# Moving the PSUM evictions of the attention stage from VectorE to ScalarE in a fused attention and feed-forward kernel

## The chip, the cores and the metric

The kernel runs on the 8 cores of one Trainium2 chip. Each core works on its own 4 of the 32 sequences and runs the same program on them. The metric is the device time of one execution in microseconds, taken on the slowest core.

## The reference

A layer of windowed attention is followed by a feed-forward layer with ternary weights. Each is wrapped in a layer norm before and one after, and added to its input. One sequence has 2048 tokens of 1024 numbers.

```python
x = x + _layernorm(attn(_layernorm(x), Wq, Wk, Wv, Wo))
x = x + _layernorm(ffn(_layernorm(x), w_gate, w_up, w_down))

# attn: 16 heads of 64
q, k, v = proj(Wq), proj(Wk), proj(Wv)
scores = einsum('bnsd,bntd->bnst', q, k) * 64 ** -0.5
mask = |s - t| <= 128, and token 0 sees and is seen by all
out = einsum('bnst,bntd->bnsd', softmax(where(mask, scores, -inf)), v)
return einsum('bsh,oh->bso', out, Wo)

# ffn: activations quantised to 8 bits per row, weights to -1, 0, 1
gate = silu(_bitlinear(x, w_gate))
return _bitlinear(gate * _bitlinear(x, w_up), w_down)
```

## The kernel before

The program has two stages. `phase_A` does the attention for all 4 sequences and, in small units between its blocks, prepares the feed-forward weights. `phase_B` does the feed-forward. The change touches `phase_A` only.

**The order is written by hand.** One walk over the program (`Walk`) is executed once for each engine. At each step the walk counts semaphores for all engines, and emits the instruction only if the step belongs to the engine whose turn it is (`self.R`: "t" TensorE, "v" VectorE, "s" ScalarE, "g" GpSimd, "q" SyncE). So every engine has its instructions in the order of the walk, and `if self.R == "v"` against `if self.R == "s"` decides which engine a step goes to. Waits are `self.w(semaphore, count)`. Each engine works in order: an instruction that waits holds up all behind it. VectorE and ScalarE also go through `ChainEng` (line 50), which makes each instruction wait for the one before it on the same engine; all their instructions therefore have line 71 in the profile, and are told apart by the names of their tiles.

**The attention.** A sequence is cut into 16 tiles of 128 tokens, and 4 tiles make a group. For each of the 16 groups (4 sequences of 4):

- `a1_stage0123` (line 439) loads the tiles to `xt` and takes the layer norm's statistics on VectorE; Ln and Exp on ScalarE make the reciprocal deviation (`statsA`), VectorE normalises `xt`. This is done ahead, for the next group, between the blocks of the present one: for one tile after a block in most groups, for two in the first group of a sequence, for none after the last two blocks of its last group.
- `a1_stage4` (line 495) takes each tile: TensorE transposes it into PSUM PC and PD (line 515), an engine copies these to `xhT4`, TensorE multiplies by Wq into PE and PF (line 546) and by Wv into PA (line 578), and the results are copied to `QTr` (times 0.125) and `Vt`.
- `k_group` (line 599) makes K for the 4 tiles in 8 products (line 609), copied from PE and PF to `KT`.
- Then come the blocks of queries that the group has made possible: 2, 4, 4 and 6 for the four groups of a sequence, 64 in all. `a2_heads` (line 626) goes through 16 heads: scores to PC or PD (line 665), Exp on ScalarE to `Asb`, the mask on VectorE, the product with `Vt` to PE or PF (line 704), the division by the row sum to `AO` on VectorE. Then `AO` is transposed to PC and PD (line 804), copied to `AOT`, and multiplied by Wo into PA or PB (line 831).
- `a2_epi` (line 845) is the epilogue of a block: ScalarE copies the product to `proj`, squares it and makes the layer norm's statistics (`statsB`), VectorE makes `ysb` and `x1sl`, ScalarE issues the write to `x1d`. It is done one block late: in the walk it comes behind `a2_heads` of the next block. At the end of a sequence the last one is done at once.

**The weights of the feed-forward** are prepared in units (`prep_units`, line 415), two after `k_group` and three after each block, what is left at the end. For each of three matrices there are 32 units "p1" (VectorE sums absolute values: `babs`, `sabs`), one for the mean, then 32 units "p2a" (VectorE makes `c1s` and `c2s`) and 32 "p2b" (TensorE transposes them, lines 385 and 388, ScalarE copies to `wtst`, SyncE stores), p2a and p2b in turn. SyncE loads `wld` for p1 and p2a into two buffers; it also works in order, so a load stands behind the store of a unit before it.

The order of the walk around a block, from `phase_A`:

```python
                ctx = self.a2_heads(s_, qb)
                if pend is not None:
                    self.a2_epi(pend)
                pend = ctx
                if idx + 1 < len(groups) and subs[qbi]:
                    self.a1_stage0123(*groups[idx + 1], sub=subs[qbi])
                self.run_prep_units(3)
```

Of the kernel before, what the change touches and what calls it, by code (L numbers as in the profile page):

```python
# [11 lines left out]
AF = mybir.ActivationFunctionType  # L12
ALU = mybir.AluOpType
# [31 lines left out]
def qslot(tg):  # L45
    return 5 if tg == 0 else tg % 5
# [45 lines left out]
class Walk:  # L92
# [405 lines left out]
    def a1_stage4(self, s_, g):  # L498
        h = self.h
        tiles = [4 * g + t for t in range(4)]  # L500
        for t4, tg in enumerate(tiles):
            i1 = 16 * s_ + tg + 1
            ts4 = t4
            kxh = i1
            for grp in range(2):
                pool = "PC" if (self.t["trgrp"] % 2 == 0) else "PD"
                self.tick("trgrp")
                kf = self.tick("f" + pool)
                if self.R == "t":
                    self.w("vXH", kxh)  # L510
                    self.pfill(pool, kf)
                    last = None
                    for j in range(4):
                        hcj = 4 * grp + j
                        last = self.e.matmul(
                            h.psum[pool][:, 128 * j:128 * (j + 1)],
                            h.xt[t4][:, 128 * hcj:128 * (hcj + 1)],
                            h.Ib[:], start=True, stop=True)
                    self.inc(last, "f" + pool, 1)
                ke = self.tick("e" + pool)  # L520
                if self.R == "v":
                    self.w("f" + pool, kf)
                    dst = h.xhT4.rearrange("p (kc t c) -> p kc t c",
                                           t=4, c=128)[:, 4 * grp:4 * grp + 4,
                                                       ts4, :]
                    i = self.e.tensor_copy(dst, h.psum[pool][:].rearrange(
                        "p (j o) -> p j o", o=128))
                    self.inc(i, "e" + pool, 1)
            self.cap(("xtfree", i1))
            exht = (self.t["ePC"], self.t["ePD"])  # L530
            for og in range(2):
                pool = "PE" if (self.t["qkgrp"] % 2 == 0) else "PF"
                self.tick("qkgrp")
                kf = self.tick("f" + pool)
                if self.R == "t":
                    self.w("ePC", exht[0])
                    self.w("ePD", exht[1])
                    if i1 == 1 and og == 0:
                        self.w("ePC", self.caps["wt_done"][0])
                        self.w("ePD", self.caps["wt_done"][1])  # L540
                    self.pfill(pool, kf)
                    last = None
                    for oc4 in range(4):
                        oc = 4 * og + oc4
                        for kc in range(HC):
                            last = self.e.matmul(  # L546
                                h.psum[pool][:, 128 * oc4:128 * (oc4 + 1)],
                                h.wqT[:, H * kc + 128 * oc:
                                      H * kc + 128 * (oc + 1)],
                                h.xhT4[:, 512 * kc + 128 * ts4:  # L550
                                       512 * kc + 128 * (ts4 + 1)],
                                start=(kc == 0), stop=(kc == HC - 1))
                    self.inc(last, "f" + pool, 1)
                ke = self.tick("e" + pool)
                if self.R == "v":
                    self.w("f" + pool, kf)
                    if og == 0 and tg >= 6:
                        wp, wv = self.caps[("a2fpa", 16 * s_ + tg - 5)]
                        self.w("f" + wp, wv)
                    if og == 0 and tg == 0 and s_ > 0:  # L560
                        wp, wv = self.caps[("a2fpa", 16 * s_)]
                        self.w("f" + wp, wv)
                    dst = h.QTr.rearrange("p (hc r c) -> p hc r c",
                                          r=6, c=128)[
                        :, 4 * og:4 * og + 4, qslot(tg), :]
                    i = self.e.tensor_scalar(
                        dst,
                        h.psum[pool][:].rearrange("p (o c) -> p o c", c=128),
                        0.125, None, ALU.mult)
                    self.inc(i, "e" + pool, 1)  # L570
            kfA = self.tick("fPA")
            self.caps[("a1fpa", i1)] = kfA
            if self.R == "t":
                self.pfill("PA", kfA)
                last = None
                for half in range(2):
                    for kc in range(HC):
                        last = self.e.matmul(
                            h.psum["PA"][:, 512 * half:512 * (half + 1)],
                            h.xhT4[:, 512 * kc + 128 * ts4:  # L580
                                   512 * kc + 128 * (ts4 + 1)],
                            h.wvT[:, H * kc + 512 * half:
                                  H * kc + 512 * (half + 1)],
                            start=(kc == 0), stop=(kc == HC - 1))
                self.inc(last, "fPA", 1)
            keA = self.tick("ePA")
            self.caps[("a1epa", i1)] = keA
            if self.R == "v":
                self.w("fPA", kfA)
                if tg == 0 and s_ > 0:  # L590
                    wp, wv = self.caps[("a2fpa", 16 * s_)]
                    self.w("f" + wp, wv)
                dst = h.Vt[:, 1040 * tg:1040 * (tg + 1)].rearrange(
                    "p (hh c) -> p hh c", c=65)[:, :, 0:64]
                i = self.e.tensor_copy(dst, h.psum["PA"][:].rearrange(
                    "p (hh c) -> p hh c", c=64))
                self.inc(i, "ePA", 1)

    def k_group(self, s_, g):
        h = self.h  # L600
        for oc in range(HC):
            pool = "PE" if (self.t["qkgrp"] % 2 == 0) else "PF"
            self.tick("qkgrp")
            kf = self.tick("f" + pool)
            if self.R == "t":
                self.pfill(pool, kf)
                last = None
                for kc in range(HC):
                    last = self.e.matmul(
                        h.psum[pool][:],  # L610
                        h.wkT[:, H * kc + 128 * oc:H * kc + 128 * (oc + 1)],
                        h.xhT4[:, 512 * kc:512 * (kc + 1)],
                        start=(kc == 0), stop=(kc == HC - 1))
                self.inc(last, "f" + pool, 1)
            ke = self.tick("e" + pool)
            if self.R == "v":
                self.w("f" + pool, kf)
                if oc == 0 and g == 0 and s_ > 0:
                    wp, wv = self.caps[("a2fpa", 16 * s_)]
                    self.w("f" + wp, wv)  # L620
                dst = h.KT[:, S * oc + 512 * g:S * oc + 512 * (g + 1)]
                i = self.e.tensor_copy(dst, h.psum[pool][:])
                self.inc(i, "e" + pool, 1)
        self.caps[("kgrp", s_, g)] = (self.t["ePE"], self.t["ePF"])

    def a2_heads(self, s_, qb):
        h = self.h
# [165 lines left out]
        for grp in range(2):  # L793
            pool = "PC" if (self.t["trgrp"] % 2 == 0) else "PD"
# [12 lines left out]
                        start=True, stop=True)  # L807
                self.inc(last, "f" + pool, 1)
            ke = self.tick("e" + pool)
            if self.R == "v":  # L810
                self.w("f" + pool, kf)
                if grp == 0 and i2 > 1:
                    wp, wv = self.caps[("a2wo", i2 - 1)]
                    self.w("f" + wp, wv)
                i = self.e.tensor_copy(h.AOT[:, 512 * grp:512 * (grp + 1)],
                                       h.psum[pool][:])
                self.inc(i, "e" + pool, 1)
        eaot = (self.t["ePC"], self.t["ePD"])
        wopool = "PA" if (i2 % 2 == 1) else "PBa"
# [815 lines left out]
```

How the kernel before makes its waits and increments, by code:

```python
    def _settle_and_wait(self):  # L77
        wk, p = self.wk, self.pend
        if p is None:
            return
        rec = wk._edge_of.get(id(p))
        if rec is not None and rec[0] is p:
            edge = rec[1:]
        else:
            self.cnt += 1
            p.then_inc(wk.h.sems[self.ser], 1)
            edge = (self.ser, self.cnt)
            wk._edge_of[id(p)] = (p, self.ser, self.cnt)
        self.raw.wait_ge(wk.h.sems[edge[0]], edge[1])
# [20 lines left out]
    def inc(self, instr, sem, n=1):  # L110
        assert instr is not getattr(self, "_last", None), f"double inc {sem}"
        instr.then_inc(self.h.sems[sem], n)
        self._last = instr
        if n == 1:
            self._edge_of[id(instr)] = (instr, sem, self.t[sem])
        else:
            self._edge_of[id(instr)] = (instr, sem, -1)
        return instr
# [1 line left out]
    def w(self, sem, val):  # L120
        if val > 0:
            self.e.wait_ge(self.h.sems[sem], val)
# [40 lines left out]
            def gq(instr):  # L163
                _k[0] += 1
                instr.then_inc(h.sems["gser"], 1)
                g.wait_ge(h.sems["gser"], _k[0])
```

## Time and profile before

| | us |
|---|---|
| Timed runs, median of 2 (lowest, highest) | 7859.47 (7838.73, 7880.2) |
| The profiled execution | 7841.3 |
| Its span on the slowest core (core 6) | 7839.4 |
| Spans of the 8 cores | 7804.7 to 7839.4 |

The profile is one execution, on the slowest core. Its span runs from the first to the last instruction, 1.9 us less than the time of that execution. The timeline gives for every instruction its start, its duration and, in brackets, how long its engine had been idle before it and what it had waited for. PE is TensorE, PEld its weight loads, DVE VectorE, ACT ScalarE, POOL GpSimd, SPq and ACTq the instructions by which SyncE and ScalarE issue DMAs. "x4" behind a row is a number of instructions told as one. The granted clock of TensorE is a share of 2.4 GHz.

### The profile page before, as it was taken

How to read it: one execution, taken by the hardware profiler on the slowest of the kernel's cores; microseconds unless marked ns; L12 is line 12 of the kernel's file. 1: busy time of each engine (PE TensorE's matmuls, PEld its weight loads, DVE VectorE, ACT ScalarE, POOL GpSimd, SP SyncE). 2: the span in 40 equal slices, each digit the busy share in tenths (PEclk: the TensorE clock that was granted, in tenths of full speed). 3: DMA queues.
4: the chain of work that ended last, by engine and by line, in shares of the span. 5: the costliest groups of instructions: out<-in, count | busy, mean ns of one | idle time of the engine just before them, and what ended most of it. 6: DMA issues, size and time to landing. Idle time of an engine off the chain costs nothing. (4 is left out here: it accounts for less than half of the span.)

```text
span 7839.4 us, 119946 instructions; the slowest of 8 cores (7804.7 to 7839.4 us)
## 1 busy us (share of the span) xinstructions
PE 5394.6 (69%) x34145; PEld 2940.4 (38%) x34578; DVE 3724.2 (48%) x8559; ACT 2567.9 (33%) x3840; POOL 92.9 (1%) x184
## 2 busy tenths in 40 slices
PE   2655676665666666666627878878877877887887
PEld 2333343443433344333323333333333333333333
DVE  4555545455554454545533444444444444444443
ACT  0223332234322351322412333333333333333333
POOL 1000000000000000000000000000000000000000
PEclk9766666665666657666558889989988988998898
DMA  3111111112111111111163223222222222222321
GB/s 104 33 49 48 44 31 33 41 37 59 37 45 33 37 39 36 37 40 50 57 186 111 91 80 100 88 74 95 88 80 91 85 87 84 92 89 76 100 88 58
DMA packets 450184, 536.24 MB, mean 68 GB/s; under 512 B 112672, under 2 KB 374816, under 8 KB 448544
## 3 DMA queue, kind: packets, MB, share of 16 engines
q1 hardware_dynamic: 407552, 427.86, 18.1%
q0 software_dynamic: 18432, 33.56, 2.8%
q10 hardware_dynamic: 23584, 67.12, 2.3%
q8 instruction: 324, 5.31, 0.3%
q14 instruction: 292, 2.39, 0.1%
HBM read 486.54 MB, written 75.50 MB: 72 GB/s over the span
## 5 line engine op out<-in xcount | busy, mean ns | idle before, releaser
L1396 PE MATMUL PA<-wd_sb,hqT 128*128 128x512 bf16 x3969 | 1032.9, 410 | 12.5 <-issue 7.5
L71 ACT ACTIVATE Asb<-PC,cm 128x512 bf16<-128x512 f32 x608 | 417.7, 687 | 1159.6 <-PE PC L665 1147.6
L1396 PEld LDWEIGHTS PA<-wd_sb,hqT 128*128 128x128 bf16 x4096 | 417.5, 105 | 477.4 <-issue 121.0
L1291 PE MATMUL PC<-I,uh 128*128 128x128 f16 x1024 | 119.1, 251 | 662.4 <-ACT hqT L71 660.1
L704 PE MATMUL PE<-Vt,Asb 128*128 128x65 bf16 x1920 | 181.5, 236 | 545.0 <-DVE Asb L71 540.4
L1166 PE MATMUL PE<-wgsl,xqT 128*128 128x512 bf16 x1984 | 478.4, 381 | 50.8 <-DMA wd_sb<-wdTd 37.1
L71 ACT ACTIVATE Asb<-PD,cm 128x512 bf16<-128x512 f32 x608 | 417.7, 687 | 245.2 <-PE PD L665 215.1
L71 DVE TENSOR_TENSOR Asb<-Asb,M_MID 128x512 bf16<-128x512 bf16 x832 | 353.9, 425 | 279.1 <-ACT Asb L71 239.4
L1174 PE MATMUL PB<-wu_sb,xqT 128*128 128x512 bf16 x2046 | 483.6, 379 | 0.1
L1166 PE MATMUL PB<-wgsl,xqT 128*128 128x512 bf16 x1984 | 480.4, 379 | 3.3
L1174 PE MATMUL PF<-wu_sb,xqT 128*128 128x512 bf16 x2016 | 478.7, 380 | 1.7
L71 DVE SCALAR_TENSOR_TENSOR Hb<-gs_sb,statsC,PF 128x512 bf16<-128x512 bf16 x256 | 191.3, 747 | 579.6 <-PE PF L1174 466.4
L71 DVE SCALAR_TENSOR_TENSOR Hb<-gs_sb,statsC,PB 128x512 bf16<-128x512 bf16 x256 | 191.3, 747 | 509.6 <-PE PB L1174 408.8
L665 PE MATMUL PC<-QTr,KT 64*128 64x128 bf16 x2432 | 343.4, 290 | 102.5 <-ACT wtst L71 56.6
L71 ACT ACTIVATE gs_sb<-PE,czero,statsC 128x512 bf16<-128x512 f32 x256 | 199.0, 777 | 583.2 <-PE PE L1166 497.5
L71 ACT ACTIVATE gs_sb<-PB,czero,statsC 128x512 bf16<-128x512 f32 x256 | 198.9, 777 | 577.4 <-PE PB L1166 508.2
L665 PE MATMUL PD<-QTr,KT 64*128 64x128 bf16 x2432 | 346.0, 291 | 54.0 <-ACT Asb L71 11.0
L71 DVE TENSOR_REDUCE hpart<-Hb 128x1 f32<-128x512 bf16 x512 | 351.2, 686 | 53.5 <-DVE Hb L71 0.5
L71 ACT ACT_TABLE_LOAD x128 | 164.2, 1283 | 642.6 <-PE PE L1166 228.2
L704 PEld LDWEIGHTS PE<-Vt,Asb 128*128 128x128 bf16 x1920 | 117.5, 118 | 655.1 <-issue 655.1
L1291 PEld LDWEIGHTS PC<-I,uh 128*128 128x128 f16 x1024 | 87.3, 111 | 728.7 <-issue 692.4
L546 PE MATMUL PE<-xhT,wqT 128*128 128x128 bf16 x2048 | 169.5, 259 | 254.5 <-DVE xhT L71 254.5
(187 smaller groups left out, 8152.5 us busy)
## 6 DMA issues: line engine op xcount, KB each, us to landing
wgsl<-wgTd SPq DMA_DIRECT2D x256, 1024.0 KB, 5.5
wld<-wg SPq DMA_DIRECT2D x64, 512.0 KB, 4.0
wld<-wu SPq DMA_DIRECT2D x64, 512.0 KB, 4.1
wld<-wd SPq DMA_DIRECT2D x64, 512.0 KB, 4.6
y<-out_sb ACTq DMA_DIRECT2D x64, 512.0 KB, 2.8
xt<-x POOLq DMA_DIRECT2D x64, 256.0 KB, 4.9
xr<-x POOLq DMA_DIRECT2D x64, 256.0 KB, 4.3
x1d<-x1sl ACTq DMA_DIRECT2D x64, 256.0 KB, 2.0
```

The lines of the kernel that those rows point to most:

```text
L71: instr = real(*a, **k)
L546: last = self.e.matmul(h.psum[pool][:, 128 * oc4:128 * (oc4 + 1)], h.wqT[:, H * kc + 128 * oc: H * kc + 128 * (oc + 1)], h.xhT4[:, 512 * k ...
L665: last = self.e.matmul(h.psum[pool][:, 128 * j:128 * (j + 1)], kslice, qslice, start=True, stop=True)
L704: last = self.e.matmul(h.psum[pool][:, 0:65], h.Asb[:, acol:acol + 128], h.Vt[:, 1040 * kb + 65 * hh:1040 * kb + 65 * (hh + 1)], start=(ki ...
L1166: last = self.e.matmul(self.ppsum(gp), h.xqT[i][:, 128 * kc:128 * (kc + 1)], h.wgsl[(kwg - 1) % 2][:, 512 * kc:512 * (kc + 1)], start=(kc ...
L1174: last = self.e.matmul(self.ppsum(up), h.xqT[i][:, 128 * kc:128 * (kc + 1)], h.wu_sb[:, INNER * kc + 512 * icb: INNER * kc + 512 * (icb + 1)],
L1291: last = self.e.matmul(ps[:, 128 * j:128 * (j + 1)], h.uh[:, 128 * icj:128 * (icj + 1)], h.I16[:], start=True, stop=True)
L1396: last = self.e.matmul(h.psum[pooldown][:, 512 * half:512 * (half + 1)], h.hqT[sl2][:, 128 * j:128 * (j + 1)], h.wd_sb[:, 1024 * icj + 512 ...
```

## The change

Five kinds of evictions of PSUM in `phase_A` go from VectorE to ScalarE: `xhT4`, `QTr`, `Vt`, `KT` and `AOT`, in all 576 instructions (`QTr` and `xhT4` have two each per tile, `KT` eight per group, `AOT` two per block). Four of the five places in the code are copies, `tensor_copy` before and `copy` now; `QTr`, a multiplication by 0.125 before, is now an ACTIVATE with the function Identity, scale 0.125 and the bias tile `czero`. The semaphores that they wait for and raise are the same, and so is their place in the walk.

```diff
@@ -518,12 +518,12 @@
-                if self.R == "v":
+                if self.R == "s":
                     self.w("f" + pool, kf)
                     dst = h.xhT4.rearrange("p (kc t c) -> p kc t c",
                                            t=4, c=128)[:, 4 * grp:4 * grp + 4,
                                                        ts4, :]
-                    i = self.e.tensor_copy(dst, h.psum[pool][:].rearrange(
+                    i = self.e.copy(dst, h.psum[pool][:].rearrange(
                         "p (j o) -> p j o", o=128))
...
@@ -563,10 +563,10 @@
-                    i = self.e.tensor_scalar(
+                    i = self.e.activation(
                         dst,
                         h.psum[pool][:].rearrange("p (o c) -> p o c", c=128),
-                        0.125, None, ALU.mult)
+                        AF.Identity, scale=0.125, bias=h.czero[:])
...
@@ -585,14 +585,14 @@
-            if self.R == "v":
+            if self.R == "s":
                 self.w("fPA", kfA)
...
-                i = self.e.tensor_copy(dst, h.psum["PA"][:].rearrange(
+                i = self.e.copy(dst, h.psum["PA"][:].rearrange(
                     "p (hh c) -> p hh c", c=64))
...
@@ -613,13 +613,13 @@
-            if self.R == "v":
+            if self.R == "s":
                 self.w("f" + pool, kf)
...
-                i = self.e.tensor_copy(dst, h.psum[pool][:])
+                i = self.e.copy(dst, h.psum[pool][:])
...
@@ -807,13 +807,13 @@
-            if self.R == "v":
+            if self.R == "s":
                 self.w("f" + pool, kf)
                 if grp == 0 and i2 > 1:
                     wp, wv = self.caps[("a2wo", i2 - 1)]
                     self.w("f" + wp, wv)
-                i = self.e.tensor_copy(h.AOT[:, 512 * grp:512 * (grp + 1)],
-                                       h.psum[pool][:])
+                i = self.e.copy(h.AOT[:, 512 * grp:512 * (grp + 1)],
+                                h.psum[pool][:])
```

The order on TensorE is the same in both kernels. On ScalarE, at the end of a block in the middle of a group (PC and PD hold first the scores of the last two heads, then the transposed AO; proj is the first step of the epilogue of the block before):

```order
 L71 ACTIVATE Asb<-PC,cm 128x512
 L71 ACTIVATE Asb<-PD,cm 128x512
+L71 CAST AOT<-PC 128x512
+L71 CAST AOT<-PD 128x512
 L71 ACTIVATE proj,statsB<-PB,czero 128x1024
 L71 ACTIVATE ysb,statsB<-proj 128x1024
```

The two copies have come in between the last Exp of the block and the epilogue. On VectorE, at the same kind of place:

```order
 L71 RECIPROCAL statsB<-PF 128x1
 L71 TENSOR_SCALAR AO<-PF,statsB 128x64
-L71 CAST AOT<-PC 128x512
-L71 CAST AOT<-PD 128x512
 L71 TENSOR_SCALAR ysb<-proj,statsB 128x1024
 L71 TENSOR_TENSOR x1sl<-xr,ysb 128x1024
```

There ysb now follows the last AO directly. On VectorE, where the last block of a group is followed by the projections of the next group's first tile (c1s and c2s are the last weight unit in between):

```order
 L71 TENSOR_SCALAR c1s<-wld,wsb 128x1024
 L71 TENSOR_SCALAR c2s<-wld,wsb 128x1024
-L71 CAST xhT<-PC 128x4x128
-L71 CAST xhT<-PD 128x4x128
-L71 TENSOR_SCALAR QTr<-PE 128x4x128
-L71 TENSOR_SCALAR QTr<-PF 128x4x128
-L71 CAST Vt<-PA 128x16x64
```

These five, and the same for the other three tiles and the eight of KT, have left VectorE there; on ScalarE they stand behind Ln and Exp of the statistics and the wtst copies of the weight units.

## Rows read from the trace of the kernel before

**Rows 1.** The page, its line of the engines: busy us (share of span) xinstructions

```profile
PE 5394.6 (69%) x34145; PEld 2940.4 (38%) x34578; DVE 3724.2 (48%) x8559; ACT 2567.9 (33%) x3840; POOL 92.9 (1%) x184
```

**Rows 2.** Windows: busy of PE, PEld, DVE, ACT, POOL; clock, DMA share, GB/s

```profile
0.00:4100.00 4100.00, 2448.39 (x19602) 1541.14 (x19746) 2090.15 (x5027) 1243.10 (x2182) 92.90 (x184) 0.67 0.20 50
1204.00:1216.00 12.00, 7.24 (x63) 4.37 (x60) 7.44 (x27) 6.78 (x11) 0.00 (x0) 0.50 0.01 1
```

**Rows 3.** Groups by line: count, busy us, mean ns, idle us before, releasers

```profile
L546 PE MATMUL PE<-xhT,wqT 128*128 128x128 bf16 x2048 | 169.5, 259 | 254.5 <-DVE xhT L71 254.5
L704 PE MATMUL PE<-Vt,Asb 128*128 128x65 bf16 x1920 | 181.5, 236 | 545.0 <-DVE Asb L71 540.4
L71 DVE TENSOR_SCALAR c1s<-wld,wsb 128x1024 bf16<-128x1024 f32 x96 | 72.3, 753 | 345.5 <-DMA wld<-wu 120.7 <-DMA wld<-wd 101.3 <-DMA wld<-wg 86.9
L71 DVE CAST xhT<-PD 128x512 bf16<-128x512 f32 x64 | 44.3, 692 | 6.8 <-DVE xhT L71 0.3
L71 DVE CAST Vt<-PA 128x1024 bf16<-128x1024 f32 x64 | 78.5, 1227 | 177.1 <-PE PA L578 177.1
L71 DVE CAST KT<-PF 128x512 bf16<-128x512 f32 x64 | 44.3, 692 | 65.7 <-PE PF L609 65.7
L71 ACT ACTIVATE wtst<-PD 128x512 bf16<-128x512 f32 x96 | 57.3, 597 | 11.5 <-PE PD L388 4.0 <-ACT wtst L71 0.7
L71 ACT ACTIVATE Asb<-PC,cm 128x512 bf16<-128x512 f32 x608 | 417.7, 687 | 1159.6 <-PE PC L665 1147.6
L71 ACT ACTIVATE gs_sb<-PE,czero,statsC 128x512 bf16<-128x512 f32 x256 | 199.0, 777 | 583.2 <-PE PE L1166 497.5
L71 ACT ACTIVATE proj<-PB,czero 128x1024 bf16<-128x1024 f32 x32 | 35.6, 1114 | 15.0 <-PE PB L831 12.2
```

**Rows 4.** Timeline, end of a middle block with babs and statistics behind it

```profile
468.11 1.11 ACT L71 ACTIVATE proj<-PB,czero 128x1024 bf16<-128x1024 f32 x1
...
471.85 0.69 DVE L71 CAST AOT<-PD 128x512 bf16<-128x512 f32 x1
...
473.09 0.55 DVE L71 TENSOR_SCALAR ysb<-proj,statsB 128x1024 bf16<-128x1024 bf16 x1 [0.55 <-ACT statsB L71]
...
484.71 1.22 DVE L71 TENSOR_REDUCE babs<-wld 128x1 f32<-128x1024 f32 x1 [1.92 <-DMA wld<-wg]
...
486.30 0.95 DVE L71 TENSOR_TENSOR Asb<-Asb,M_MID 128x512 bf16<-128x512 bf16 x2
```

**Rows 5.** Timeline, a middle block where weights are quantised

```profile
919.71 0.20 ACT L71 ACTIVATE statsA<-statsA 128x1 f32<-128x1 f32 x1
...
921.02 0.60 ACT L71 ACTIVATE wtst<-PD 128x512 bf16<-128x512 f32 x1
...
922.16 0.63 SPq L352 DMA_DIRECT2D wld<-wg  x1
...
927.41 0.75 DVE L71 TENSOR_SCALAR c1s<-wld,wsb 128x1024 bf16<-128x1024 f32 x1 [5.04 <-DMA wld<-wg]
```

**Rows 6.** Timeline, from one steady tile of the projections to the next

```profile
1258.42 1.23 DVE L71 CAST Vt<-PA 128x1024 bf16<-128x1024 f32 x1 [2.76 <-PE PA L578]
...
1261.49 1.95 PE L546 MATMUL PE<-xhT,wqT 128*128 128x128 bf16 x32 [2.79 <-DVE xhT L71]
```

**Rows 7.** Timeline, start of a group, one wtst copy before it

```profile
2602.07 0.60 ACT L71 ACTIVATE wtst<-PD 128x512 bf16<-128x512 f32 x1
...
2611.61 1.65 PE L546 MATMUL PE<-xhT,wqT 128*128 128x128 bf16 x14 [8.42 <-DVE xhT L71]
```

**Rows 8.** Timeline, start of a group, a second pair of wtst copies before it

```profile
1683.17 0.60 ACT L71 ACTIVATE wtst<-PD 128x512 bf16<-128x512 f32 x1
...
1687.90 2.40 PE L546 MATMUL PE<-xhT,wqT 128*128 128x128 bf16 x21 [3.40 <-DVE xhT L71]
```

**Rows 9.** Timeline, first exp and first masks behind the K products

```profile
586.46 0.69 ACT L71 ACTIVATE Asb<-PC,cm 128x512 bf16<-128x512 f32 x1 [68.47 <-PE PC L665]
...
588.90 0.96 DVE L71 TENSOR_TENSOR Asb<-Asb,M_MID 128x512 bf16<-128x512 bf16 x2
```

More of the change, by code:

```diff
@@ L809, in a2_heads @@
             ke = self.tick("e" + pool)
-            if self.R == "v":
+            if self.R == "s":
                 self.w("f" + pool, kf)
```

## The prediction

> **What bounds the kernel now.** I read the page's engine line first [rows 1]: TensorE (PE) is busy 69% of the span, VectorE (DVE) 48%, ScalarE (ACT) 33%. An average over two stages says little, so the windows came next [rows 2]: the attention stage, which the change touches, takes the first 4,100 us of the span, with PE busy 60%, DVE 51% and ACT 30% of it, at a mean granted clock of 0.67. During the heads the clock is at 0.50 already, the lower level of 1.2 GHz, so a longer wait ahead of them cannot slow them that way. No engine is full there. The stage is a chain of hand-overs between engines that each work strictly in order. Then the groups by line [rows 3]: PE waits 254.5 us for the DVE copies of xhT before its 64 Q products, and 540.4 us for masks on Asb before A*V products. DVE in turn waits 345.5 us before c1s, almost all for the DMA of wld. Last the timeline, block by block, to see which wait ends last.
>
> A block of 128 queries that is followed by another ("mid" block, 48 of 64) looks the same everywhere. Take the one that ends at 472.5 [rows 4]. ACT starts the epilogue of the block before it (proj) at 468.11, as soon as its last exp is done, while PE and DVE still finish the heads. DVE makes the AOT copies until 472.54, and its ysb, which needs the epilogue's last result, starts 0.55 us later, at 473.09. From there DVE never rests except for data: x1sl, the statistics of one tile of the next group, xt, three weight tiles (babs; the third waits 1.92 us for its load), and the first mask at 486.30, whose row has no idle time: its data were there, DVE was not free. So from AOT to the first mask the block is bound by DVE's own row of work, and whatever starts ysb later starts the mask later. Where weights are being quantised [rows 5], the same chain goes through ACT, SP and a DMA: Exp of the statistics ends at 919.91, wtst is copied until 921.62, SP then stores it and issues the next load at 922.16, and c1s starts when it lands, at 927.41, after 5.04 us of idle time.
>
> **The change part by part.** 576 evictions leave DVE for ACT: 128 xhT, 128 QTr, 64 Vt, 128 KT, 128 AOT. PE's order is the same.
>
> Price of one. DVE takes 692 ns for 128x512 and 1227 ns for 128x1024 [rows 3]. ACT has never run this CAST. Its nearest rows are wtst, a plain copy of 128x512 from PSUM, at 597 ns, exp with a bias tile at 687, and at the dear end gs_sb at 777, where scale and bias are both tiles. For 128x1024 I add the step from 687 (512 columns) to 1114 (proj, 1024 columns), 427 ns, to 597: 1.02 us. I take the 597 row, since wtst is the same work; the bounds are 597 and 777. The Trainium skill (ScalarE: Activation LUTs, "What ACT_TABLE_LOAD costs") gives 186 ns + 0.833 ns per column for immediate operands, 612 ns here; the row says 597, and with 612 the sum would be about 3 us larger. [...] So the price of the copies does not speak against the change; their place in the queue does.
>
> 1. *AOT now stands ahead of the epilogue on ACT.* The copies end 2 x (692-597) = 0.19 us earlier. But proj, which ran at 468.11, now starts after them. From proj to ysb is 473.09 - 468.11 = 4.98 us. New ysb: 472.54 - 0.19 + 0.09 + 4.98 = 477.42, where 473.09 stood: 4.33 us later; with the mean over the blocks, ysb at AOT end + 0.50, it is 4.38. DVE has nothing else it may do in that time, since ysb is next in its order. Queued behind it on ACT are the x1d write, the statistics' Ln and Exp, wtst and the next exps.
>  - Mid blocks with babs and statistics: 14 x 4.38 = 61.3 us.
>  - Mid blocks with babs and no statistics, as the last ones: 6 x 4.38 = 26.3 us.
>  - Mid blocks with c1s and statistics: here wtst must wait for the Exp, which moves from 919.91 to 924.3. In before wtst often waited for PE instead: its first copy starts 6.84 us after AOT on the mean of the 22 (6.1 to 7.5), and now at 10.75. 22 x 3.91 = 86.0 us.
>  - Two mid blocks with c1s and no statistics, and four with no epilogue pending: the Wo products, about 5.5 us long, cover the epilogue. 6 x -0.2 = -1.2 us.
>  - The last block of all: +1.6 us, since a load that is waited for anyway takes the rest.
>  Sum 174.0 us.
>
> 2. *Steady tiles of the projection stage.* For tiles 2 to 4 of each of 16 groups PE idles 2.80 us between V and Q [rows 6]: DVE evicts Vt, then xhT twice. On ACT 0.20 + 2 x 0.095 = 0.39 us less: 48 x -0.39 = -18.7 us.
>
> 3. *First tiles.* 254.5 - 48 x 2.80 = 120 us of idle time, in 16 places. xhT no longer stands behind babs and c1s in DVE's order, but it now stands behind the delayed Exp and wtst on ACT. In the place at 2611.61 [rows 7] the last wtst copy ends at 2602.67; it will end at 2607.05, two copies and 0.15 us later PE starts, at 2608.5 instead of 2611.6: -3.1 us. Four such places (-3.1, -3.0, -5.6, -3.9) give -15.6; four with babs, worked in the same way from their Exp (-3.3, -4.6, -4.0, -3.9), -15.8. Where a second wtst stands last [rows 8], it ends at 1683.77, now 4.1 us later, and PE starts at 1689.4 instead of 1687.9: three such places +4.9, one at the start of quantising +4.0. Three ends of a sequence, where ACT also waits for x1sl before the x1d write: +4.0 together. The very first: -0.2. Sum -18.7 us.
>
> 4. *After the K products.* KT and QTr are covered on either engine: each KT copy on DVE had waited for PE [rows 3], which takes about 1.73 us per product. In six groups DVE did two babs after the last KT and before the first mask, at 588.90 [rows 9], though its exp had ended at 587.15. It can do them during the projections now, and the mask starts with its exp: 6 x -1.7 = -10.2 us.
>
> The feed-forward stage is the same code. Sum: 174.0 - 18.7 - 18.7 - 10.2 = +126.4 us. The profiled execution took 7841.3 us (span 7839.4); 7841.3 + 126.4 = 7968 us. The median of the two timed runs was 18 us above the profiled one, so a median might read up to 7986.
>
> Bounds: evictions at 777 add 0.18 us to each copy on the path: 48 x 0.54 + 64 x 0.36 + 16 x 0.36 = 55 us, 8022. At 687, half of that, 7995. A cheaper end than 597 has no row. The 86.0 is the term with the longest chain; if it were nothing, 7882.
>
> **The rivals.**
> - *A: the evictions are dearer on ACT than the wtst row.* For it: xhT, Vt and QTr are written in pieces (4x128, 16x64), which no ACT row shows, and Vt with gaps. Against: DVE takes the same 692 ns for pieces and for one run [rows 3]. At 777 it gives 8022.
> - *B: DVE's relief wins (the other side).* DVE idles 345.5 us before c1s for DMAs. If the loads came at the same time as before, ysb and the statistics could slide into that idle time in mid blocks, and only the gains would stay: -18.7 - 18.7 - 10.2, and -0.2 for 48 mid blocks, -57 us, 7784. It decides where a wait for wld of over 4.4 us stands behind ysb and the load's issue does not move. Against: rows 5 show that SP issues the load 0.5 us after the store that waits for wtst, which moves too; in babs blocks the third load is issued only when the first babs is done.
> - *C: only the quantising blocks absorb the delay*, through earlier loads, now that DVE frees wld sooner in the projections: 7968 - 86 = 7882.
>
> **How the numbers follow.** Forecast 0.70 (own range 7930 to 8010: +-10% on the 174, and the median's 18), A 0.14, C 0.09, B 0.07. The time is the forecast's, 7968. The range, 7870 to 8040, reaches C below and A above and leaves out B. This kernel's measurement tells about 2%, 157 us, from no change: the line is at 7998. The forecast crosses it with about 0.10 of its 0.70, A with about 0.12: slower 0.22. Faster by over 2% needs more than all the gains, 0.03. Within 2%: 0.75.
>
> **What would show it.** In the changed profile DVE's idle time before ysb, waiting for ACT statsB, should grow from under 1 us to about 5 us in 60 blocks; proj should start just after AOT; PE's wait before the first Asb product in a mid block grows by about 4 us; the wait before Q falls from 2.80 to about 2.4 us in steady tiles, and L546's total from 254.5 to about 217; ACT CAST should read about 597 ns. The second window, from the feed-forward's start, keeps its length. The prediction is wrong if mid blocks keep their period of 39 to 41 us, or if ACT CAST reads over 690 ns.

## The result: 1.45% slower, and the profile after

| | us |
|---|---|
| Kernel before, median of 10 runs of that comparison (lowest, highest) | 7883.57 (7835.2, 7969.27) |
| Changed kernel, median of 11 runs (lowest, highest) | 8040.26 (7943.31, 8111.39) |
| Ratio (95% interval) | 1.0145 (1.009 to 1.020) |

In many executions of every kernel here the cores of one die or of both run at a lower granted clock and take longer; such runs are left out of the ratios, so 1.0145 is smaller than what the two medians give. The fastest executions, 7943.3 against 7835.2, are 108 us apart. Forecast were +126 us. Both lie within the 2% that this measurement tells from no change, but the interval leaves out 1: the loss is small and real.

A steadier measure than the whole time is the start of the feed-forward, the first weight load of L1166 on a core: all that the change touches lies before it. On core 6 of the kernel before and then of the changed one (behind the durations in ns stand its first and last start in the window asked for):

```profile
L1166 PEld LDWEIGHTS PE<-wgsl,xqT x225: 95/98/151, 4134.5 to 4499.9; 128*128 128x128 bf16 x113
```
```profile
L1166 PEld LDWEIGHTS PE<-wgsl,xqT x168: 95/98/152, 4244.4 to 4496.3; 128*128 128x128 bf16 x168
```

The attention stage is 109.9 us longer. The windows of the changed kernel, same core, cut there (busy us of PE, PEld, DVE, ACT, POOL; clock):

```profile
0.00:4244.00 4244.00, 2440.37 (x19602) 1534.08 (x19746) 1657.16 (x4451) 1621.82 (x2758) 92.00 (x184) 0.67 0.20 51
4244.00:7900.00 3656.00, 2915.48 (x14423) 1384.95 (x14710) 1626.88 (x3516) 1310.35 (x1639) 0.00 (x0) 0.90 0.28 87
```

Against [rows 2], DVE is busy 433 us less in the stage and ACT 379 us more, and the stage is longer all the same. The mean clock is 0.67 in both. The page's engine line (of the slowest core, here core 1) says the same of the whole run, beside [rows 1]:

```profile
PE 5542.8 (69%) x34578; PEld 2958.2 (37%) x34578; DVE 3287.4 (41%) x7983; ACT 2947.3 (37%) x4416; POOL 92.3 (1%) x184
```

The groups by line, core 6, answer to [rows 3]:

```profile
L704 PE MATMUL PE<-Vt,Asb 128*128 128x65 bf16 x1920 | 180.6, 235 | 575.5 <-DVE Asb L71 569.4 <-issue 1.3
...
L546 PE MATMUL PE<-xhT,wqT 128*128 128x128 bf16 x2048 | 165.7, 255 | 187.4 <-ACT xhT L71 187.4
...
L71 ACT CAST Vt<-PA 128x1024 bf16<-128x1024 f32 x64 | 65.0, 1015 | 176.5 <-PE PA L578 176.5
...
L71 ACT ACTIVATE QTr<-PE,czero 128x512 bf16<-128x512 f32 x64 | 44.0, 687 | 194.1 <-PE PE L546 194.1
...
L71 ACT CAST KT<-PF 128x512 bf16<-128x512 f32 x64 | 37.5, 586 | 72.8 <-PE PF L609 72.8
...
L71 ACT CAST AOT<-PC 128x512 bf16<-128x512 f32 x64 | 37.5, 586 | 199.2 <-PE PC L804 199.2
...
L71 DVE TENSOR_SCALAR ysb<-proj,statsB 128x1024 bf16<-128x1024 bf16 x64 | 35.0, 546 | 449.4 <-ACT statsB L71 449.0 <-DVE sabs L71 0.3
```

Read the last row first. DVE now waits 449.0 us in front of ysb for ACT's statsB; before it was this:

```profile
L71 DVE TENSOR_SCALAR ysb<-proj,statsB 128x1024 bf16<-128x1024 bf16 x64 | 35.0, 546 | 34.4 <-ACT statsB L71 32.3 <-DVE AOT L71 1.4 <-DVE sabs L71 0.3
```

Two things are in the 415 us more. In each of 60 blocks ysb comes 4.35 us later (on the mean 7.16 us behind the start of AOT's transposes on PE, 2.81 before), which is 261 us and is what the kernel can lose by. The rest is DVE's own relief: it has no AOT to copy in the meantime. PE's wait for Q, 254.5 before, is 187.4 now, and the copies are shorter on ACT (586 and 1015 ns against 692 and 1227). The mid block of [rows 4], on core 6 of the changed kernel:

```profile
470.81 0.59 ACT L71 CAST AOT<-PC 128x512 bf16<-128x512 f32 x1 [3.00 <-PE PC L804]
471.48 0.59 ACT L71 CAST AOT<-PD 128x512 bf16<-128x512 f32 x1
472.16 1.11 ACT L71 ACTIVATE proj<-PB,czero 128x1024 bf16<-128x1024 f32 x1
...
477.14 0.55 DVE L71 TENSOR_SCALAR ysb<-proj,statsB 128x1024 bf16<-128x1024 bf16 x1 [7.38 <-ACT statsB L71]
...
489.27 1.22 DVE L71 TENSOR_REDUCE babs<-wld 128x1 f32<-128x1024 f32 x1 [2.44 <-DMA wld<-wg]
...
490.86 0.95 DVE L71 TENSOR_TENSOR Asb<-Asb,M_MID 128x512 bf16<-128x512 bf16 x2
```

Look at the 3.00 in the first row: ACT stands idle for 3 us before the AOT copy, waiting for PE's transposes. In the kernel before it spent just this time on the epilogue [rows 4]. Now the epilogue waits in line behind a copy that waits for its data. From AOT's end to ysb it is 5.07 us, 0.55 before, and the first mask follows 13.72 us behind ysb, as in [rows 4] (13.21) but for half a microsecond more waiting for a load.

### The profile page after: what moved, and what is told of

Its sections match the earlier page's. It is cut to its first block and busy times, and to the rows that moved or that the text cites. A ratio compares the mean times of both kernels' runs of the same rounds, so it can differ in the third digit from the quotient of the medians.

```text
span 8044.7 us, 120379 instructions; the slowest of 8 cores (7926.8 to 8044.7 us)
## 1 busy us (share of the span) xinstructions
PE 5542.8 (69%) x34578; PEld 2958.2 (37%) x34578; DVE 3287.4 (41%) x7983; ACT 2947.3 (37%) x4416; POOL 92.3 (1%) x184
## 5 line engine op out<-in xcount | busy, mean ns | idle before, releaser
L1396 PE MATMUL PA<-wd_sb,hqT 128*128 128x512 bf16 x4096 | 1081.5, 419 | 0.0
L1166 PE MATMUL PE<-wgsl,xqT 128*128 128x512 bf16 x2048 | 507.1, 393 | 42.8 <-DMA wd_sb<-wdTd 37.3
L1174 PE MATMUL PF<-wu_sb,xqT 128*128 128x512 bf16 x2048 | 505.9, 392 | 0.0
L1174 PE MATMUL PB<-wu_sb,xqT 128*128 128x512 bf16 x2048 | 503.7, 391 | 0.0
L1166 PE MATMUL PB<-wgsl,xqT 128*128 128x512 bf16 x2048 | 503.5, 390 | 0.0
L71 ACT ACTIVATE uh<-Hb,b,statsC 128x2048 f16<-128x2048 bf16 x128 | 268.0, 2093 | 150.2 <-DVE statsC L71 140.9
```

What stands on the lines that cost most here:

```text
L71: instr = real(*a, **k)
L1166: last = self.e.matmul(self.ppsum(gp), h.xqT[i][:, 128 * kc:128 * (kc + 1)], h.wgsl[(kwg - 1) % 2][:, 512 * kc:512 * (kc + 1)], start=(kc ...
L1174: last = self.e.matmul(self.ppsum(up), h.xqT[i][:, 128 * kc:128 * (kc + 1)], h.wu_sb[:, INNER * kc + 512 * icb: INNER * kc + 512 * (icb + 1)],
L1396: last = self.e.matmul(h.psum[pooldown][:, 512 * half:512 * (half + 1)], h.hqT[sl2][:, 128 * j:128 * (j + 1)], h.wd_sb[:, 1024 * icj + 512 ...
```

## The experiments

Two theories. **Q**, the place in the queue: the loss comes from AOT standing ahead of the epilogue in ACT's in-order queue, and the four other moves gain. **E**: the evictions as such are dearer on ACT, or take time from its Exp work. The column "start" is the first L1166, the median of the 8 cores, less that of the kernel before (4120.6 us; its cores are from 4103.8 to 4134.5, so some 15 us are within its scatter; by the last four cores alone the change is at +109 and "AOT back" at -130, so the column is good to some 20 us). "Fastest" is the fastest execution of each; the kernel before had 7825.8 to 7835.2 in the four comparisons. Numbers by part of the stage, where they are given, are core 6 against core 6.

| kernel | moved to ACT | ratio (95%) | fastest | start |
|---|---|---|---|---|
| the change | all five | 1.0145 (1.009–1.020) | 7943.3 | +122 |
| the change again | all five | 1.0138 (1.008–1.019) | 7938.9 | +136 |
| AOT back | xhT, QTr, Vt, KT | 0.9803 (0.972–0.988) | 7712.1 | -111 |
| AOT alone | AOT | 1.0261 (1.018–1.034) | 8055.1 | +212 |
| epilogue waits | none | 1.0379 (1.031–1.045) | 8161.9 | +263 |
| epilogue first | all five | 0.985 (0.977–0.993) | 7729.5 | -103 |
| AOT and Vt back | xhT, QTr, KT | none | 7707.6 | -168 |
| xhT alone | xhT | 0.9727 (0.962–0.984) | 7666.5 | -168 |
| xhT alone again | xhT | 0.9757 (0.971–0.980) | 7666.2 | -164 |
| QTr and KT alone | QTr, KT | 0.997 (0.989–1.006) | 7826.9 | 0 |
| Vt alone | Vt | none | 7819.6 | -78 |
| second AOT alone | half of AOT | 1.0258 (1.019–1.032) | 8055.4 | +221 |
| xhT, and AOT where free | xhT, 8 AOT | 0.9779 (0.973–0.983) | 7673.1 | -142 |

"None": their executions gave no interval; these two stand on their traces.

**1. AOT back on VectorE.** One edit to the changed kernel:

```diff
-            if self.R == "s":
+            if self.R == "v":
...
-                i = self.e.copy(h.AOT[:, 512 * grp:512 * (grp + 1)],
-                                h.psum[pool][:])
+                i = self.e.tensor_copy(h.AOT[:, 512 * grp:512 * (grp + 1)],
+                                       h.psum[pool][:])
```

> The changed kernel with only the two AOT evictions given back to VectorE, so that ScalarE's queue behind the attention blocks is again in the order of before; xhT, QTr, Vt and KT stay on ScalarE. Theory Q (place in the queue: the change costs time because the AOT evictions stand ahead of the epilogue of the block before in ScalarE's in-order queue, and a block's ysb then starts 5.07 us after the second AOT eviction is released instead of 0.50): the gap between a block's Wo and the next block's mask is as before (no change), the projections keep their gain (-41 us), K to mask keeps its gain (-6 us), the first tile behind each mid-sequence epilogue gains too (some -60 us over 15 places), the start -2 us: some 110 us FASTER than before, near 7730 us, ratio 0.986, first feed-forward row on core 6 near 4025 us against 4134.5. Rival E (the evictions themselves are dearer on ScalarE or steal from its Exp work): still 1.005 to 1.012 times before, since four of the five moved evictions are kept.

Measured 0.9803, start -111 us. By part on core 6: projections -49.3, K to mask -11.2, first tiles -67.7, heads and mid gaps together -8.2, tail -4.6, start -1.6. Four of five moved evictions are still there and the kernel is faster than before, so E falls. The rows of core 6:

```profile
L704 PE MATMUL PE<-Vt,Asb 128*128 128x65 bf16 x1920 | 180.7, 235 | 515.1 <-DVE Asb L71 507.7 <-issue 2.1
...
L546 PE MATMUL PE<-xhT,wqT 128*128 128x128 bf16 x2048 | 156.8, 248 | 160.5 <-ACT xhT L71 160.5
```

PE's wait for masks is below the 540.4 us of before, and its wait for xhT falls further than in the changed kernel.

**2. AOT alone on ScalarE.** The same lines the other way round, in the kernel before.

> The kernel before with only the two AOT evictions moved to ScalarE; the four others stay on VectorE. Theory Q: all of the loss is in this part, and nothing is there to pay for it: the gap between Wo and next mask +161 us over the 48 blocks, the first tiles +55 us over 15 places, the tail +6: some 220 us slower, near 8060, ratio 1.028; ysb starts about 5.5 us after the AOT matmuls' release (5.07 in the changed kernel). Rival E: the AOT evictions are 128 of the 896 moved, so about a seventh of the change's loss, +15 us, ratio 1.002.

Measured 1.0261, start +212 us. On core 6 heads and mid gaps +153.0, first tiles +58.2: as Q has it. (The expectation, with its 128 of 896, miscounts the moves: AOT is 128 of 576, 22%, so E should have said +27 us; that is as far off.) Runs 1 and 2 together make +101 us, the change itself +122; on core 6 alone +59 and +110. So the two parts do not add up to the whole by 20 to 50 us. On core 6, 21 of the 51 us are in the busy time of the Q products (14.7 us less in the changed kernel, 26.9 and 8.6 less in runs 1 and 2); the rest stays open.

**3. The delay without the work.** In the kernel before, ScalarE's half of the epilogue also waits for both AOT copies:

```diff
         if self.R == "s":
             self.w("f" + wopool, kfA)
+            self.w("ePC", self.t["ePC"])
+            self.w("ePD", self.t["ePD"])
             if ksp > 1:
```

> The kernel before, no eviction moved; only a wait is added: ScalarE's half of the epilogue (ysb and the statistics) waits until VectorE has evicted the AOT of the next block. It has the delay of the moved AOT without any work on ScalarE. Theory Q: slower by as much as the kernel with only AOT moved, and some more, as VectorE's AOT evictions are the longer ones: near 8080, ratio 1.031, ysb starting some 5.5 us later than before. Rival E: no eviction is moved, so no change at all, ratio 1.000.

Measured 1.0379, start +263 us. No eviction is moved, and it is the slowest of all: ysb comes 4.74 us later than before, 4.37 in run 2. Its timeline, core 6, a mid block with babs:

```profile
490.79 0.69 DVE L71 CAST AOT<-PD 128x512 bf16<-128x512 f32 x1
491.69 1.11 ACT L71 ACTIVATE proj<-PB,czero 128x1024 bf16<-128x1024 f32 x1 [4.73 <-DVE AOT L71]
...
496.68 0.55 DVE L71 TENSOR_SCALAR ysb<-proj,statsB 128x1024 bf16<-128x1024 bf16 x1 [5.19 <-ACT statsB L71]
```

ACT idles 4.73 us with proj's data in place. That is the loss of the change in pure form. This decides between Q and E: E had said no change.

**4. The evictions kept, the order mended.** The changed kernel, with ScalarE's half of the epilogue (proj to Exp) taken out of `a2_epi` and called ahead of the AOT copies:

```diff
+        if prev is not None:
+            self.a2_epi_s(prev)
         for grp in range(2):
             pool = "PC" if (self.t["trgrp"] % 2 == 0) else "PD"
...
-                ctx = self.a2_heads(s_, qb)
+                ctx = self.a2_heads(s_, qb, pend)
```

> The changed kernel with all five evictions on ScalarE, but ScalarE's half of the epilogue of the block before (ysb, statistics, Ln, Exp) is written ahead of the two AOT evictions in its queue. Theory Q: the wait of ysb for the AOT transposes goes; in the mid blocks that wait for babs nothing is lost against before, in those that wait for c1s about 1.5 us each (22 x 1.5 = 33 us, the AOT evictions being the later ones now), the first tiles about -50 us, the projections -41, K -6, the blocks without an epilogue -9: some 75 us faster than before, near 7766, ratio 0.990. Rival E: the same evictions run on the same engine, so the loss of the change stays: ratio 1.013.

Measured 0.985, start -103 us. All five moves are there, and only the order differs from the change. Its timeline:

```profile
459.75 0.58 ACT L71 CAST AOT<-PC 128x512 bf16<-128x512 f32 x1
459.98 0.55 DVE L71 TENSOR_SCALAR ysb<-proj,statsB 128x1024 bf16<-128x1024 bf16 x1 [3.11 <-ACT statsB L71]
460.43 0.58 ACT L71 CAST AOT<-PD 128x512 bf16<-128x512 f32 x1
461.64 4.65 PE L833 MATMUL PA<-woT,AOT 128*128 128x512 bf16 x15 [3.43 <-ACT AOT L71]
```

Now the AOT copies are the later ones and PE waits 3.43 us for them. Wo starts 1.4 us later per block (+90.4 us over 64), but the mask is not waiting for Wo: the 48 mid gaps, counted from Wo, shrink by 57.9 us, against 68 us by which their Wos start later. Net they lose some 10 us, and the 22 of them that wait for c1s some 18, where 33 had been expected.

One number per kernel puts runs 1 to 4 in a row: the mean from the start of AOT's transposes on PE to DVE's ysb, over 59 or 60 blocks of core 6, is 2.81 us before, 7.16 in the changed kernel, 2.80 in run 1, 7.18 in run 2, 7.55 in run 3 and 2.79 in run 4. The three kernels over 7 us are slower than before (+122, +212, +263) and the other three are not (0, -111, -103), wherever the work is: all five moves stand on both sides.

**5. What gains among the rest.** Two theories again. **P**: a copy is worth moving where it stands in series with another on the same engine, or behind work with a longer wait. **S**: what counts is that a copy is shorter on ACT, or that DVE has less to do. The edits are of the same form as in run 1, applied to the tiles named.

> The kernel before with only the two xhT evictions of each tile on ScalarE. Theory P: steady idle ahead of L546 from 2.80 to about 1.16 us, 48 x 1.64 = 79 us; the first tiles, where xhT stood behind VectorE's share of the epilogue, gain what they gain with AOT alone back, some 60 us; in all about -139 us, ratio 0.982. Rival S (copies are shorter on ScalarE, order of queues without effect): 128 copies x 0.106 us = 14 us, ratio 0.998.

> The kernel before with only the Vt eviction on ScalarE, the two xhT behind it stay on VectorE. Theory P: the two engines work side by side here too: idle ahead of a steady L546 from 2.80 to about 1.45 us (2.80 less Vt's 1.23 and the 0.1 between, as the xhT transposes are done 0.3 us behind V's last matmul, plus nothing), 48 x 1.3 = 62 us; nothing at the first tiles, where no Vt stands ahead of xhT; ratio 0.992. Rival S: 64 copies x 0.21 = 13 us, ratio 0.998.

> The kernel with AOT back on VectorE, and Vt back there too: only xhT, QTr and KT on ScalarE. In a steady tile Vt and the two xhT of the next tile become ready together (Vt 1220.59, transposes done 1220.9 in the run with AOT back) and stand one behind the other on ScalarE: 1.01 + 0.59 + 0.59 us in series. Theory P (two engines in parallel): with Vt on VectorE the first xhT starts a microsecond sooner, the idle ahead of a steady L546 goes from 2.31 to about 1.16 us, 48 x 1.15 = 55 us more gained than with AOT alone back; against before about -198 us, ratio 0.975, first feed-forward row on core 6 near 3937 against 4134.5 before and 3991.9 with AOT alone back. Rival S (what counts is how short each copy is, and VectorE's Vt is 1227 ns against 1015): no gain over AOT alone back, or a loss of 0.2 us a tile, 10 us: ratio 0.982 to 0.983.

> The kernel before with only the QTr and KT evictions on ScalarE. No wait of TensorE ends with a QTr; the KT ones stand ahead of the heads, where K to mask gained 11 us with AOT alone back. Theory P: -10 us, ratio 0.999, steady idle still 2.80. Rival: relief of VectorE as such pays (256 of the 448 evictions outside AOT are moved, so some half of the 143 us): ratio 0.991.

Measured: xhT alone -168 us of start, Vt alone -78, AOT and Vt back -168, QTr and KT 0. P has the sign right each time and the size within some 30 us; S had -14 us for xhT, -13 for Vt and no gain from giving Vt back. For QTr and KT the two differ by less than the ratio's interval (0.989 to 1.006; P had 0.999, relief of VectorE 0.991), and it is the start, 0 and not some -70 us, that speaks for P. The steady tile shows why; with xhT alone (second run, core 6):

```profile
1204.49 1.23 DVE L71 CAST Vt<-PA 128x1024 bf16<-128x1024 f32 x1 [2.76 <-PE PA L578]
1204.69 0.59 ACT L71 CAST xhT<-PC 128x512 bf16<-128x512 f32 x1 [9.15 <-PE PC L515]
1205.36 0.59 ACT L71 CAST xhT<-PD 128x512 bf16<-128x512 f32 x1
1206.19 1.95 PE L546 MATMUL PE<-xhT,wqT 128*128 128x128 bf16 x32 [1.43 <-ACT xhT L71]
```

and in the changed kernel:

```profile
1286.66 1.01 ACT L71 CAST Vt<-PA 128x1024 bf16<-128x1024 f32 x1 [2.76 <-PE PA L578]
1287.77 0.59 ACT L71 CAST xhT<-PC 128x512 bf16<-128x512 f32 x1
1288.44 0.59 ACT L71 CAST xhT<-PD 128x512 bf16<-128x512 f32 x1
1289.27 1.95 PE L546 MATMUL PE<-xhT,wqT 128*128 128x128 bf16 x32 [2.31 <-ACT xhT L71]
```

The three copies become ready within half a microsecond. On one engine they run one behind the other, on DVE for 2.80 us of PE idle time [rows 6], on ACT for 2.31. Split over both engines, either way, it is 1.43 (xhT on ACT) or 1.69 (Vt on ACT). The expected 1.16 and 1.45 were too low by about 0.25. With xhT alone this is because the first xhT waits for its transposes, which end 0.2 us behind Vt's release. By moving both, the change gave away most of what either move alone brings. The first tiles gain 62 us with xhT alone and nothing (+3.8) with Vt alone; QTr and KT gained 11.2 us between K and mask, which does not show in the start of that run.

The gain of xhT alone was forecast as 139 us and is 164 to 168. Idle time in steady tiles explains 48 x 1.37 = 66 us and the first tiles 62. Projections alone gained 107.5 us on core 6, 42 more than their idle time. That is in the Q products themselves. Before, those into PE were busy for 169.5 us [rows 3] and those into PF for 145.2:

```profile
L546 PE MATMUL PF<-xhT,wqT 128*128 128x128 bf16 x2048 | 145.2, 237 | 0.0
```

With xhT alone it is:

```profile
L546 PE MATMUL PE<-xhT,wqT 128*128 128x128 bf16 x2048 | 141.9, 234 | 119.7 <-ACT xhT L71 119.7
L546 PE MATMUL PF<-xhT,wqT 128*128 128x128 bf16 x2048 | 130.4, 224 | 0.0
```

Together they are 42 us less for the same products; the section on the hardware comes back to it.

**6. Half the AOT work.** The kernel before with one AOT copy of two on ScalarE.

> The kernel before with only the second of a block's two AOT evictions (64 of the 128) on ScalarE, ahead of the epilogue. Theory Q: the wait is for the queue, not for the work: ScalarE's proj still starts only behind that eviction, so VectorE's ysb comes about 3.9 us later than before (5.07 behind the eviction's end, which is some 0.4 us earlier than with both moved, against 4.3 us): nine tenths of the loss of both, first feed-forward row +190 us over the median core of before (4120.6), ratio 1.024. Rival W (the loss goes by the work moved): half, +106 us, ratio 1.013.

Measured 1.0258, start +221 us: as much as with both, where W had half. The mean from transposes to ysb is 6.94 us. The expectation of nine tenths was slightly low. One copy in the wrong place costs what two do.

**7. AOT where no epilogue waits.** xhT alone, plus AOT on ScalarE in the four blocks that begin a sequence.

> xhT alone on ScalarE, and AOT there only in the blocks that have no epilogue of an earlier block pending (the first of each sequence, 4 of 64). Theory Q: there the AOT evictions delay nothing and leave VectorE free 2.2 us sooner, as in the changed kernel and with AOT alone moved (-8.7 and -8.0 us over four): some -8 us against xhT alone, first feed-forward row near 3944 on the median core, ratio about 0.972. If AOT costs on ScalarE wherever it stands, +4.4 us each, 18 us more than xhT alone.

Against the repeat of xhT alone the four gaps concerned are 8.1 us shorter on core 6 (-8 expected). The whole is not faster, though: start -142, ratio 0.9779, fastest 7673.1. The projections took 49.9 us more there, and the 32 Q products into PE read 2.26 us instead of 1.95 in 19 of 64 tiles. The edit need not be the cause: the first run of xhT alone, without it, has 2.26 us in 8 tiles of core 6 and in none of cores 0 to 5. The profiled execution was one of 7743.7 us, and between the fastest, 7673.1 and 7666.2, a gain of 8 us would be hard to see. The local gain is shown, a gain in time is not.

**8. The change and xhT alone, once more, side by side.**

> The changed kernel once more, on the chip of the two others: ratio 1.014 to 1.016 as measured, first feed-forward row about 122 us behind before on the median core. If the loss was the chip's, it is not there.

> xhT alone on ScalarE once more, on the chip of the changed kernel: ratio 0.973 to 0.980 (first feed-forward row 168 us ahead of before on the median core, and 168 of 7840 is 0.979). If its first measurement owed something to the chip, nearer 1.

Measured 1.0138 and 0.9757, start +136 and -164. Both were as expected. On one chip, side by side, the fastest executions are 7938.9 and 7666.2: moving one of the five evictions rather than all saves 273 us. This is the best version of the study.

## Why the prediction was right

The forecast was 7968 us, +126, within 2%. The comparison gave 1.0145, which on the 7859.5 it started from is 7973; the fastest runs gave +108. Term by term, core 6 against core 6. The blocks' own numbers run from Wo's start to the next block's mask, with 0.25 us per block taken off, by which Wo itself starts sooner behind the shorter copies (the first tiles too; the very first, -2.0, is counted with them):

| term | forecast | measured |
|---|---|---|
| 14 mid blocks, babs and statistics | +61.3 | +61.0 |
| 6 mid blocks, babs | +26.3 | +20.7 |
| 22 mid blocks, c1s and statistics | +86.0 | +86.7 |
| the 6 others | -1.2 | -7.6 |
| last block, tail | +1.6 | +6.2 |
| steady tiles and the rest of the projections | -18.7 | -37.9 |
| first tiles | -18.7 | -10.7 |
| after the K products | -10.2 | -8.6 |
| sum | +126.4 | +109.8 |

The three large terms, +173.6 forecast and +168.4 measured, carry the result, and that is not luck. The small ones miss on both sides (-19.2 and -6.4 against +8.0, +4.6 and +1.6) and partly cancel.

*Step 1, the queue.* Right in place and size: ysb comes 5.07 us after AOT, as the working had it (0.09 + 4.98), and the term with the longest chain (wtst, store, load, c1s) is off by 0.7 us. The first wtst copy of those blocks starts 10.65 us after AOT on the mean, 10.75 had been forecast. Runs 1, 2, 3, 4 and 6 show the mechanism from five sides. Two of the signs that were named read otherwise. DVE's idle time before ysb was to be "about 5" and is 7.5 us in 60 blocks, since the sign left out that DVE no longer copies AOT in that time. And PE's wait before a mid block's first Asb product grew by 1.4 us and not by 4: with the waits ahead of it in the same gap, for wtst and c2s, it is 3.5. Missed was a gain inside it: in the four blocks with no epilogue pending DVE, free of AOT, starts the next tile's statistics before AOT is done, and the mask comes 2.2 us sooner. The forecast had counted them as covered by Wo, -0.2 each.

*Step 2, steady tiles.* The mechanism was right, the size too small: 0.49 us per tile, not 0.39, since the copies take 586 and 1015 ns and not the assumed 597 and 1020, and the hand-over is shorter. That is about -23.5 us. The remaining -14 of the line is in the products' own time (the Q products are busy 14.7 us less), for which the prediction had no term.

*Step 3, first tiles.* Too large a gain. The places are 15 gaps, each a sum of a loss and a gain. Run 2 has the loss alone, +58.2, run 1 the gain alone, -67.7. The forecast had the net of two large numbers 8 us off, nearly all at the three ends of sequences, where xhT now waits on ACT behind a whole epilogue. One such place, at 1121.93 on core 6:

```profile
1120.43 0.59 ACT L71 CAST xhT<-PC 128x512 bf16<-128x512 f32 x1 [2.56 <-DVE x1sl L71]
...
1121.93 3.45 PE L546 MATMUL PE<-xhT,wqT 128*128 128x128 bf16 x32 [8.11 <-ACT xhT L71]
```

Places with one pair of wtst came out as described there: the gap that ends at 2611.61 [rows 7] is 3.0 us shorter, -3.1 had been forecast. The idle time in the row is no measure of that. It fell from 8.42 to 1.07 us, because PE now does most of its waiting earlier in the gap: over the 15 gaps PE idles 42 us less before Q, but 33 us more before the transposes of xt and of c1s. So L546's total came to 187.4 and not to the forecast 217, and the gaps were no shorter for it.

*Step 4.* Right, also in size: in the six groups that were named the mask comes 10.2 us sooner in sum, -10.2 had been forecast. The ten others, for which the forecast had nothing, lose 1.6. With AOT back the whole was -11.2.

*The rivals.* A, dearer evictions: the rows read 586 ns, below its lower end. B and C did not come: the mid blocks with c1s lost the full 86.7 us. DVE's total wait before c1s did grow, from 345.5 us to

```profile
L71 DVE TENSOR_SCALAR c1s<-wld,wsb 128x1024 bf16<-128x1024 f32 x96 | 72.3, 753 | 600.6 <-DMA wld<-wu 355.3 <-DMA wld<-wd 106.9 <-DMA wld<-wg 80.8
```

but that is neither the loss nor room for ysb. Five waits of 54 to 65 us, 288 together, make it: there DVE idles through the whole projection stage, which no longer needs it. With AOT back, where nothing is delayed, the same row has 606.5. In the mid blocks that wait for c1s, DVE's idle time before it is 5.2 us per block, 5.8 before, while c1s itself starts 4.0 us later behind AOT: the load is issued later by as much, as [rows 5] had suggested.

*The price of a copy.* The Trainium skill (ScalarE: Activation LUTs, "Rules for kernel authors") sends multiplications to VectorE, as up to about three times faster there in bf16. QTr, the one multiplication of the five, reads f32 from PSUM and takes 692 ns on VectorE and 687 on ScalarE, so that advantage is not there for this read. The Trainium skill's 186 ns + 0.833 ns per column for an ACTIVATE with immediate scale and bias (same page, "What ACT_TABLE_LOAD costs") makes, as an estimate, 612 and 1039 ns, against 586 and 1015 measured for the copies. With 612 the prediction's sum would be larger by 4.6 us, by its own weights for the bounds, and not by about 3.

What the prediction did not see at all is that the other four moves, without AOT, are worth 111 us, and one of them alone 165.

## What to carry to other kernels

Moving an operation to another engine moves it in two in-order queues. Before the price of the operation, ask what stands behind it on the new engine while it waits for its data: here copies of 0.6 us delay the epilogue by 4.4 us per block, because it had been using their wait. And where several copies become ready together, spread them over two engines rather than move them all to the better one.

## What the runs showed of the hardware

- A wait of PE is paid a second time through its clock. At the group start of [rows 7] the kernel before has 8.42 us of idle time, and the first 3.4 us of Q products run at a granted clock of 0.53, which is near 1.2 GHz; the 32 products take 3.45 us. In the run with xhT alone PE had been busy 5.29 of the 7 us before that place:

```profile
2611.60:2615.00 3.40, 3.38 (x34) 3.40 (x35) 0.00 (x0) 0.00 (x0) 0.00 (x0) 0.53 0.00 0
2615.00:2619.00 4.00, 3.95 (x44) 2.77 (x43) 1.38 (x2) 0.00 (x0) 0.00 (x0) 1.00 0.00 0
```
```profile
2500.20:2502.00 1.80, 1.80 (x33) 1.80 (x34) 0.00 (x0) 0.00 (x0) 0.00 (x0) 1.00 1.20 128
2502.00:2507.00 5.00, 5.00 (x51) 3.23 (x48) 2.20 (x3) 0.00 (x0) 0.00 (x0) 1.00 0.50 137
2493.00:2500.00 7.00, 5.29 (x35) 2.63 (x33) 4.27 (x10) 2.86 (x6) 0.46 (x2) 0.81 0.41 87
```

  The first two rows are the kernel before, back at 1.00 (2.4 GHz) only from 2615; the three others are xhT alone, at 1.00 from the first product, which then take 1.95 us. Taking away 7.4 us of idle time saved 1.5 us more. It is not in every place: six first tiles of that run with 0.98 to 1.33 us of idle time before them still show 3.29 to 3.57 us, so idle time just before is not all that decides. The changed kernel shows it at the very same place: it too has 1.07 us of idle time there, but PE had been busy only 1.61 of the 7 us before, the clock is at 0.50, and the 32 products take 3.57 us:

```profile
2679.00:2686.00 7.00, 1.61 (x24) 1.14 (x20) 5.00 (x10) 2.87 (x6) 0.87 (x2) 0.93 0.40 88
2686.00:2689.70 3.70, 3.52 (x34) 3.55 (x35) 0.00 (x0) 0.00 (x0) 0.19 (x1) 0.50 1.01 234
```
- ScalarE copies 512 columns of f32 from PSUM in 586 ns, whether written in pieces (xhT, 4 x 128) or in one run (KT, AOT). As an ACTIVATE with a scale and a bias tile, as in QTr, the same 512 columns take 687 ns. VectorE takes 692 ns for either.
